# Softmax attention slots: one head's maximum from PSUM, the other head copied to SBUF by ScalarE and reduced later

### Which function is being tuned?

```python
def _L2_attn_b_ref(x, Wq, bq, Wk, bk):
    ...
    q = (x @ Wq + bq).reshape(B, N, H, Dh).transpose(0, 2, 1, 3)
    k = (x @ Wk + bk).reshape(B, N, H, Dh).transpose(0, 2, 1, 3)
    v = k
    scale = C ** (-0.5)
    attn = jnp.einsum('bhnd,bhmd->bhnm', q, k) * scale
    attn = jax.nn.softmax(attn, axis=-1)
    out = jnp.einsum('bhnm,bhmd->bhnd', attn, v)
    return out.transpose(0, 2, 1, 3).reshape(B, N, C)
```

### What does the change do?

In the three stages (not in the encoder) VectorE first takes the maximum of head 0 alone; ScalarE copies the scores of head 1 to a tile in SBUF at the start of its step; VectorE goes on to the pair of heads 2 and 3, and takes the maximum of head 1 from SBUF last. The turned scores wait for the first of these maxima and for the copy. A unit now counts three maxima. In the masked stages the scores of the two query tiles lie side by side without a gap, so that the copy is 384 (causal) or 320 (window) columns, and 512 in the unmasked stage.

```diff
-    def __init__(self, units, early, late, extra, mask=None, first=()):
+    def __init__(self, units, early, late, extra, mask=None, first=(), hold=False):
...
+        self.maxima = 3 if hold else 2
...
+        self.key_n = [hi - lo for lo, hi in self.keys]
+        self.key_width = sum(self.key_n)
...
+        if a.maxima == 3:
+            self.kept = st.sb("kept", [P, 512])
...
     if u:
-        pe.wait_ge(s.maxed, 2 * u)
+        pe.wait_ge(s.maxed, a.maxima * (u - 1) + 2)
...
     if u + 1 < a.U:
-        pe.wait_ge(s.maxed, 2 * (u + 1) + 1)
+        pe.wait_ge(s.maxed, a.maxima * (u + 1) + 1)
+        if a.maxima == 3:
+            pe.wait_ge(s.held, u + 2)
...
-    pe.wait_ge(s.maxed, 2 * (u + 1))
+    pe.wait_ge(s.maxed, a.maxima * (u + 1))
...
+def slot_hold_act(act, a, b, u):
+    s = b.sems
+    act.wait_ge(s.scored, 2 * u + 1)
+    if u:
+        act.wait_ge(s.maxed, a.maxima * u)
+    act.activation(b.kept[:, 0:a.key_width], b.R[:, a.scores_at(u, 0), :][:, 1, 0:a.key_width], ACT.Copy)\
+       .then_inc(s.held, 1)
+
+def slot_maxima_of(dve, a, b, u, heads, S):
+    at = slice(32 * heads[0] + a.HD, 32 * heads[-1] + a.HD + 1, 32)
     if a.mask is None:
+        return dve.tensor_reduce(b.negm[:, u % 2, :, at].rearrange("p t h -> p h t"),
+                                 S[:, :, 0:a.key_width].rearrange("p h (t k) -> p h t k", t=TT), AX_X, ALU.max,
+                                 negate=True)
+    for t in range(TT):
+        ins = dve.tensor_reduce(b.negm[:, u % 2, t, at], S[:, :, a.keys_at(t)], AX_X, ALU.max, negate=True)
+    return ins
+
+def slot_max_dve(dve, a, b, u):
+    s = b.sems
+    pairs = [b.R[:, a.scores_at(u, p), :] for p in range(2)]
+    dve.wait_ge(s.scored, 2 * u + 1)
+    if a.maxima == 3:
+        slot_maxima_of(dve, a, b, u, (0,), pairs[0][:, 0:1, :]).then_inc(s.maxed, 1)
     else:
+        slot_maxima_of(dve, a, b, u, (0, 1), pairs[0]).then_inc(s.maxed, 1)
+    dve.wait_ge(s.scored, 2 * u + 2)
+    slot_maxima_of(dve, a, b, u, (2, 3), pairs[1]).then_inc(s.maxed, 1)
+    if a.maxima == 3:
+        dve.wait_ge(s.held, u + 1)
+        slot_maxima_of(dve, a, b, u, (1,), b.kept[:].unsqueeze(1)).then_inc(s.maxed, 1)
...
                 for u in a.steps:
+                    if u + 1 < U:
+                        slot_hold_act(act, a, b, u + 1)
                     for item in a.early(u):
```

More of the change, by code:

```diff
@@ L219, in at, with keys_at @@
         return slice(kt * self.n[0], kt * self.n[0] + self.n[kt])
+    def keys_at(self, t):
+        return slice(t * self.key_n[0], t * self.key_n[0] + self.key_n[t])
     def pair(self, first, p):
@@ L261, in __init__ @@
         self.scored = st.sem("scored")
+        self.held = st.sem("held")
         self.maxed = st.sem("maxed")
@@ L470, in slot_scores_pe @@
             rows = slice(32 * h, 32 * (h + 1))
-            last = pe.matmul(S[h][:, t * T:t * T + hi - lo], b.qk[rows, r % 2, 0, c, t * P:(t + 1) * P],
+            last = pe.matmul(S[h][:, a.keys_at(t)], b.qk[rows, r % 2, 0, c, t * P:(t + 1) * P],
                              b.qk[rows, r % 2, 1, c, lo:hi], start=(t == 0), stop=(a.mask is None and t == TT - 1),
@@ L479, in slot_scores_pe @@
                 lo, hi = a.masked[t]
-                at = t * T + lo - a.keys[t][0]
+                at = a.keys_at(t).start + lo - a.keys[t][0]
                 last = pe.matmul(S[h][:, at:at + hi - lo], g.ident_bf[:], g.masks[a.mask][:, t, lo:hi],
@@ L594, in slot_cut_pool @@
         ins.then_inc(s.masked, 1)
-def slot_max_dve(dve, a, b, u, p):
+def slot_hold_act(act, a, b, u):
     s = b.sems
-    dve.wait_ge(s.scored, 2 * u + p + 1)
-    S = b.R[:, a.scores_at(u, p), :]
-    at = slice(64 * p + a.HD, 64 * p + a.HD + 33, 32)
-    if a.mask is None:
-        ins = dve.tensor_reduce(b.negm[:, u % 2, :, at].rearrange("p t h -> p h t"),
-                                S.rearrange("p h (t k) -> p h t k", t=TT), AX_X, ALU.max, negate=True)
-    else:
[L607 to L611, removed]
+    act.wait_ge(s.scored, 2 * u + 1)
[5 more added lines that the diff above has]
+    at = slice(32 * heads[0] + a.HD, 32 * heads[-1] + a.HD + 1, 32)
+    if a.mask is None:
+        return dve.tensor_reduce(b.negm[:, u % 2, :, at].rearrange("p t h -> p h t"),
[10 more added lines that the diff above has]
+        slot_maxima_of(dve, a, b, u, (0,), pairs[0][:, 0:1, :]).then_inc(s.maxed, 1)
+    else:
+        slot_maxima_of(dve, a, b, u, (0, 1), pairs[0]).then_inc(s.maxed, 1)
[4 more added lines that the diff above has]
+        slot_maxima_of(dve, a, b, u, (1,), b.kept[:].unsqueeze(1)).then_inc(s.maxed, 1)
 def slot_add_max_dve(dve, a, b, u):
@@ L643, in slot_attention_stage @@
         early[3], late[2] = [("y", -1)], [("t", -1)]
-    a = SlotPlan(B, early, late, 4, mask, [("h", 0), ("qk", 0), ("v", 0), ("h", 1)])
+    a = SlotPlan(B, early, late, 4, mask, [("h", 0), ("qk", 0), ("v", 0), ("h", 1)], hold=True)
     U, NC = a.U, a.NC
@@ L767, in _ @@
                     if u + 1 < U:
-                        for p in range(2):
-                            slot_max_dve(dve, a, b, u + 1, p)
+                        slot_max_dve(dve, a, b, u + 1)
                     for item in a.early(u):
```

### What did one profiled run look like?

The page is one execution under the profiler, slowest core; times in us unless marked ns, Lnnn a source line. Parts: engine busy times, 40 slices in busy tenths (PEclk is TensorE's granted clock), DMA queues, the critical chain, the costliest instruction groups (busy, mean ns, idle before and its releaser), DMA issues. The chain is left out here.

```text
span 3100.8 us, 62274 instructions
## 1 busy us (share of the span) xinstructions
PE 2725.2 (88%) x24165; PEld 1790.4 (58%) x24165; DVE 1915.6 (62%) x4333; ACT 1395.4 (45%) x2898; POOL 1098.9 (35%) x1448
## 2 busy tenths in 40 slices
PE   7999699978799968897888799997999979889997
PEld 2343367756467755565555576664666657556664
DVE  7889554556455566634674566665677736556764
ACT  5656144434244435422453345443555524345553
POOL 4878444224344223312112333330222236312223
PEclk9899799999799988879999999998999999999999
DMA  2000200011000001110101000002222201112221
GB/s 81 1 1 1 79 18 19 7 25 29 25 18 20 7 1 46 51 47 18 32 22 31 16 1 1 1 1 67 62 83 72 72 19 30 56 45 76 71 83 47
DMA packets 62498, 107.09 MB, mean 35 GB/s; under 512 B 8138, under 2 KB 47062, under 8 KB 61440
## 3 DMA queue, kind: packets, MB, share of 16 engines
q1 hardware_dynamic: 56832, 94.63, 10.2%
q0 software_dynamic: 5376, 8.47, 1.0%
HBM read 79.66 MB, written 23.86 MB: 33 GB/s over the span
## 5 line engine op out<-in xcount | busy, mean ns | idle before, releaser
L569 ACT ACTIVATE s_sT<-s_R 128x1024 f32<-128x1024 f32 (+2 forms) x448 | 415.6, 947 | 157.5 <-PE s_R L500 157.3
L604 DVE TENSOR_REDUCE s_negm<-s_R 128x4 f32<-128x1024 f32 x320 | 376.6, 1219 | 87.8 <-PE s_R L471 85.5
L471 PE MATMUL s_R<-s_qk 32*128 32x256 f32 (+2 forms) x3584 | 241.8, 382 | 94.3 <-ACT s_sT L569 67.0
L500 PE MATMUL s_R<-s_qA,s_qk 32*128 32x256 f32 (+2 forms) x3584 | 241.3, 383 | 20.5 <-DVE s_negm L604 12.6
L622 DVE TENSOR_TENSOR s_qA<-s_qk,s_OB 128x256 f32<-128x256 f32 x224 | 94.2, 421 | 265.7 <-PE s_OB L543 259.0
L471 PEld LDWEIGHTS s_R<-s_qk 32*128 32x128 f32 x3584 | 159.2, 185 | 144.8 <-issue 122.4
L520 PE MATMUL s_OB<-s_sT,s_v 128*32 128x256 f32 (+2 forms) x3584 | 225.7, 370 | 10.2 <-ACT s_sT L569 6.4
L500 PEld LDWEIGHTS s_R<-s_qA,s_qk 32*128 32x128 f32 x3584 | 163.2, 185 | 105.5 <-issue 102.4
L576 ACT ACTIVATE s_oc<-s_OB 128x256 f32<-128x256 f32 x224 | 85.8, 383 | 272.1 <-PE s_OB L520 268.0
L1519 POOL TENSOR_TENSOR s_pr<-s_pr,s_rinv 128x1024 f32<-128x1024 f32 x64 | 121.1, 1893 | 220.0 <-DVE s_rinv L1629 220.0
L1601 ACT ACTIVATE s_pr<-s_S,s_negmax 128x256 f32<-128x256 f32 x256 | 118.5, 470 | 135.5 <-DVE s_negmax L1632 135.5
(11 more groups left out here) (611 smaller groups left out, 6206.3 us busy)
## 6 DMA issues: line engine op xcount, KB each, us to landing
s_wB<-enc_b SPq DMA_DIRECT2D x32, 962.5 KB, 4.7
s_scratch<-s_pk SPq DMA_DIRECT2D x58, 256.0 KB, 2.0
s_qk<-s_scratch SPq DMA_DIRECT2D x232, 64.0 KB
s_wA<-enc_a SPq DMA_DIRECT2D x32, 193.0 KB, 3.9
big<-moe SPq DMA_DIRECT2D x2, 2347.0 KB, 10.8
all_W<-weights SPq DMA_DIRECT2D x2, 2199.5 KB, 12.8
big<-routed SPq DMA_DIRECT2D x2, 2084.0 KB
s_returned<-s_back SPq DMA_DIRECT2D x2, 1024.0 KB
```

The source lines that it names most:

```text
L471: last = pe.matmul(S[h][:, t * T:t * T + hi - lo], b.qk[rows, r % 2, 0, c, t * P:(t + 1) * P], b.qk[rows, r % 2, 1, c, lo:hi], start=(t == ...
L500: last = pe.matmul(b.R[:, a.turned_at(u, h // 2), :][:, h % 2, a.at(kt)], b.qk[rows, r % 2, 1, c, kt * P:(kt + 1) * P], b.qA[rows, u % 2, ...
L569: act.activation(b.sT[:, u % (a.lag + 1), 2 * p:2 * p + 2, 0:a.width], b.R[:, a.turned_at(u, p), 0:a.width], ACT.Exp).then_inc(s.expd, 1)
L604: ins = dve.tensor_reduce(b.negm[:, u % 2, :, at].rearrange("p t h -> p h t"), S.rearrange("p h (t k) -> p h t k", t=TT), AX_X, ALU.max, n ...
```

### How long did it take before?

| what | value |
|---|---|
| median of 3 runs | 3105.68 us (3104.74 to 3111.06) |
| profiled execution, its span | 3102.63 us, 3100.8 us |
| TensorE, VectorE, ScalarE, GpSimd busy | 2725.2, 1915.6, 1395.4, 1098.9 us |
| causal, unmasked, window stage: about | 641 to 800, 1477 to 1640, 2510 to 2675 us |
| window stage, TensorE's scores (L471) waiting for the exponential | 5.4 us in 17 waits |
| window stage, turned scores (L500) waiting for a maximum | not listed |
| exponentials L569, all stages | 448 at a mean of 947 ns |
| ScalarE copy of 256 columns from PSUM (L576) | 224 at a mean of 383 ns |

### What happened to the run time?

Run time stayed within half a per cent, down by 0.48%.

The changed kernel took 3093.48 us (median of 5 runs, 3084.03 to 3093.88); the kernel before, in 5 runs, 3104.74 us (3102.43 to 3111.06). The ratio is 0.9952, with a 95% interval of 0.9934 to 0.997: 9 to 20 us faster, 11.3 us by the medians and 15.0 us by the means. The profiled execution took 3093.88 us, its span is 3092.2 us.

The account below looks back on a forecast made before the run. The prediction took a closed ring of scores, first pair's maximum, turned scores, first exponential and next scores to bound units without extra projections; -7.7 - 2.5 + 1 = -9.2 us gave 3096.5 us, range 3090 to 3104.

Parts of the forecast that it names:

- a ring of scores: All three stages: this closed ring sets the time of a unit without extra projections; TensorE stands idle twice in it.
- the wait for the release: Unmasked stage: TensorE's idle time before the turned scores, for the first pair's maximum, 7.7 us in 18 waits, nearly all regained.
- what the masked stages pay: Causal stage: two more instructions a unit put the last maximum some 0.25 us later, against room of about 0.4 us.
- half of the causal stage's 5.2 us of waits for the release: Causal stage: of 5.2 us of TensorE's waits before the turned scores, half was counted as gain, 2.5 us.
- The term that was furthest off: Window stage: no wait of the turned scores for a maximum listed, so nothing to gain, perhaps 1 us to lose.
- The sum: All three stages: -7.7 unmasked, -2.5 causal and +1 window make -9.2 us.
- Room behind the release: Unmasked unit: turn of the output ends at 1570.68 us, exponential at 1571.14, leaving room for a last maximum 0.1 to 0.15 later.
- The way to a slower kernel: Masked stages: last maximum delays 64 units by 0.25 us, 16 us against 7.7 gained; chance of over 0.2% slower 0.06.

### Why was the prediction right on the release and wrong on the masked stages?

- **What bounded the stages.** The prediction named a ring of scores, VectorE's maximum of the first pair, turned scores, first exponential and next scores. This is the cause of the gain, and it is shown: with all the work of the change, but the first bank pair released by the second instead of the first of VectorE's maxima, the kernel took 3115.75 us, 22 us more than the changed one (3093.48) and 10.6 us more than before. Unmasked units without a projection took 4.88 us before, 4.46 after and 5.08 so. So the earlier release is the main cause of the measured gain: the turned scores of such a step started 2.54 us after its first scores before, and 2.12 us after them with the change.
- **Where it acts.** Unmasked steps in which TensorE projects queries and keys or values took 5.49 and 5.07 us in either kernel, except for the first one (4.89 and 4.48 us), which has no product with V yet; the rest of the gain is in the other half of the steps, as the waits had said.
- **The unmasked stage.** Forecast -7.7 us, all of the wait for the release; it gave 6.5 us. Units without a projection, and those with the turn of a coming batch's input alone, won 0.42 or 0.43 us each (4.88 to 4.46 us and 5.01 to 4.58 us); two of the last ones less (4.63 and 4.87 us were left).
- **The step that failed: what the masked stages pay.** The prediction put the last maximum 0.25 us later there, counted half of the causal stage's 5.2 us of waits for the release, and gave the window stage a loss of 1 us. The causal stage gave 3.35 us and the window stage a gain of 1.4 us. The term that was furthest off is that of the window stage, with the wrong sign. VectorE's maxima of a causal unit took 1.95 us before and 2.07 us after (708.20 to 710.27 us), 0.12 us more instead of 0.25; in the unmasked stage it was 2.35 and 2.42 us, 0.07 instead of 0.1 to 0.15. Something was paid: causal steps with the turn of a coming batch's input won 0.15 or 0.16 us, where those without won 0.26. The rows of single reductions overlap: a maximum of one head (0.69 us) and one of two (1.22 us), one behind the other, take 1.82 us and not 1.91, and so a sum of durations is too high. The Trainium skill, page "VectorE: DVE Perf Modes", section "The DRAIN you can't avoid", says that a following Vector instruction that is not held starts earlier; the trace agrees.
- **The window stage had a wait for the release, and the prediction took it to have none.** It stood as "not listed" among the figures before. TensorE's waits from 2526.3 to 2672.8 us in the kernel before do have this line, of two waits only:

```profile
PE s_R L500 <- DVE s_negm L609: 1.1, 2, 0.8
```

  What the gain came from is not booked even there. In a unit without a projection the maximum of the first pair ended 2.14 us after the first scores, and TensorE stood still for 0.12 us between the product with V and the turned scores. Product with V, turned scores and next scores of such a unit, before:

```profile
2606.88 0.75 PE L520 MATMUL s_OB<-s_sT,s_v 128*32 128x192 f32 x16
2607.75 0.83 PE L500 MATMUL s_R<-s_qA,s_qk 32*128 32x192 f32 x16
...
2609.45 0.83 PE L471 MATMUL s_R<-s_qk 32*128 32x128 f32 x16 [0.29 <-ACT s_sT L569]
```

  and after:

```profile
2598.99 0.75 PE L532 MATMUL s_OB<-s_sT,s_v 128*32 128x192 f32 x16
2599.67 0.83 PE L512 MATMUL s_R<-s_qA,s_qk 32*128 32x192 f32 x16
2600.67 0.44 PE L546 MATMUL s_OB<-all_ident,s_negm 128*128 128x128 f32 x2 [0.18 <-DVE s_negm L627]
...
2601.38 0.83 PE L481 MATMUL s_R<-s_qk 32*128 32x128 f32 x16
```

  From product with V to turned scores it is 0.87 us before and 0.68 after; the turn of the maxima now waits 0.18 us, which fits into the 0.29 us in which TensorE waited for the exponential. The unit went from 3.99 to 3.81 us. Steps with a projection or a turn of input kept their 4.70 and 4.29 us, so this was to be had in one unit of four.
- **The sum.** -6.5, -3.35 and -1.4 us make -11.3 us, where the forecast had -9.2. That the medians differ by 11.3 us too is in part luck: the ratio of all runs gives -14.9 us (0.48%, where 0.30% was forecast; interval 9 to 20 us), and the two profiled spans differ by 8.6 us, although the three stages differ by 13.9 us from their first to their last scores: the rest, whose work the change leaves alone, took longer in the execution after. Of it, the last encoder stage took 374.4 us before and 373.7 after, and what stands ahead of the causal stage 3.1 us more after. So what the ratio has beyond the 11.3 us is not shown to come from the change: whether some of the last 3 us is real stays open, and the interval allows both.
- **Room behind the release.** The forecast left 0.46 us between the turn of the output and the end of the exponential, and held that it would not be used up. Most of it was: the two chains now end within 0.1 us of each other in an unmasked unit, and the turn of the maxima waits for VectorE (7.3 us in 19 waits). With the last maximum made 0.65 us later the kernel took 3123.49 us, 30 us more, and unmasked units without a projection rose by 0.45 us, so some 0.2 us were left. That a still earlier release would therefore give little is argued from this, and was not run.
- **The way to a slower kernel** (the later last maximum delays all 64 masked units by 0.25 us, about 3114 us) did not come: it was 0.12 us later, and the units got shorter. The mechanism is real, though: with two more reductions ahead of that maximum, a causal unit without a projection rose by 0.40 us. The 3115.75 us with the late release is another thing, and its being near 3114 us is chance: there the wait for the last maximum had vanished.

### What carries over to other kernels?

When a buffer is freed by one engine that has several pieces to read, let that engine do the least it must before the release, move the rest aside with an engine that has idle time at that moment, and put the moved piece last in the first engine's order. The order matters as much as the split: here the same instructions made the kernel 11 us faster or 11 us slower. Before counting on a second such step, look which wait now ends last, and compare the interval of one step between two traces: here it mostly repeated to 0.01 us, where the total moved by several.

### What did the runs show of the hardware?

- VectorE's maximum over 512 columns took 0.66 to 0.70 us from PSUM (mean 0.68) and 0.68 us from SBUF, in the unmasked stage of the changed kernel, so the move to SBUF makes the maximum itself no cheaper. The Trainium skill, page "VectorE: DVE Perf Modes", section "The perf-mode tier table (the rule you actually need)", has `tensor_reduce` at the same single rate for both memories; the trace agrees.
- ScalarE's copy of 512 columns took 0.60 us while VectorE read the other bank of the pair, starting at the same 1563.75 us. That is within 0.01 us of what the line between its 0.38 us for 256 columns and 1.02 us for 1024 gives (0.59 us), so no loss to the neighbour shows. The Trainium skill, page "PSUM — Partial Sum Buffer", section "Specifications (TRN2)", lets the two engines read in parallel at full rate when their banks differ; the trace agrees.
- A wait of TensorE of 2.0 and 3.0 us for a DMA was followed by a unit of 5.34 and 5.36 us where 3.9 to 4.4 us stood in the four runs with waits under 1 us: such a wait cost more than its own length. Behind both the granted clock was lower (0.75 from 2546 to 2550 us in the kernel before, 0.57 over the same stretch with the change in the window stage alone), and the product with V of that unit took 1.30 us in place of 0.75.
